# Both layers of a leaf in one on-chip array, and one copy for both layers of a step's second leaf

### What is the reference?

```python
for _ in range(DEPTH):                       # DEPTH = 4, so 16 leaves
    score = einsum('nd,nd->n', xf, node_w[cur]) + node_b[cur]
    cur = 2 * cur + 1 + (score >= 0)
leaf = cur - N_NODES
hidden = relu(einsum('nd,ldh->lnh', xf, w1) + b1) * one_hot(leaf).T    # 256 -> 64
out    = einsum('lnh,lho->no', hidden, w2) + one_hot(leaf) @ b2        # 64 -> 256
...
q, k, v = fff(x, q_...), fff(x, k_...), fff(x, v_...)
attn = softmax(q @ k.T * 256 ** -0.5)
h = h + attn @ v
```

### What was edited?

Each leaf's up pack (130 columns: two halves of the up weights, the bias, a spare column; 128 partitions) and its down weights (256 columns, of which 65 partitions are used) stand beside each other as 386 columns of one array of 128 partitions, loaded with one DMA a tree in the place of two. VectorE stages a step with two copies in the place of three: the up pack of the first leaf (128x130), and all 386 columns of the second (128x386). The first down matmul still reads the first leaf's down weights where they lie, now at `leaf * 386 + 130`. TensorE's wait ahead of the down matmuls for the third copy is gone. The host pads the down weights with zeros to 128 partitions.

```diff
-W1_TREE, W2_TREE = LEAVES * UP_PACK, LEAVES * D
+LEAF_PACK = UP_PACK + D
+W_TREE = LEAVES * LEAF_PACK
...
-        w1_sb = [over(f"w1_{t}", at, [128, W1_TREE]) for t, at in enumerate((AT_Q, AT_K, AT_SOFT))]
-        w2_sb = [over(f"w2_{t}", at, [128, W2_TREE]) for t, at in enumerate((AT_Q + W1_TREE, AT_K + W1_TREE, AT_W2))]
-        w_sb = over("w", AT_W, [128, W_BUFS, PAIR, UP_PACK])
-        w2b_sb = over("w2b", AT_W2B, [128, W_BUFS, D])
+        leaf_sb = [over(f"leaf_{t}", at, [128, LEAVES, LEAF_PACK]) for t, at in enumerate((AT_Q, AT_K, AT_SOFT))]
+        w_sb = over("w", AT_W, [128, W_BUFS, UP_PACK])
+        wb_sb = over("wb", AT_WB, [128, W_BUFS, LEAF_PACK])
...
             def load_weights(tree):
-                sp.dma_start(w1_sb[tree][:, :], w1[tree, :, :]).then_inc(w_in[tree], 16)
-                sp.dma_start(w2_sb[tree][0:UP_COLS, :], w2[tree, :, :]).then_inc(w_in[tree], 16)
+                sp.dma_start(leaf_sb[tree][:, :, :].rearrange("p l n -> p (l n)"), leaf_w[tree, :, :]).then_inc(w_in[tree], 16)
...
             def stage_weights(i):
                 tree = i // STEPS
                 if i % STEPS == 0:
-                    dve.wait_ge(w_in[tree], 32)
+                    dve.wait_ge(w_in[tree], 16)
                 if i >= W_BUFS:
                     dve.wait_ge(down_done, i - W_BUFS + 1)
                 leaves = [leaf_of(words, PAIR * i + h) for h in range(PAIR)]
-                for h in range(PAIR):
-                    nc.vector.tensor_copy(w_sb[:, i % W_BUFS, h, :], w1_sb[tree][:, bass.ds(leaves[h] * UP_PACK, UP_PACK)]
-                                          ).then_inc(w_staged, 1)
-                nc.vector.tensor_copy(w2b_sb[0:UP_COLS, i % W_BUFS, :], w2_sb[tree][0:UP_COLS, bass.ds(leaves[1] * D, D)]
-                                      ).then_inc(w_staged, 1)
+                packs = leaf_sb[tree][:, :, :].rearrange("p l n -> p (l n)")
+                nc.vector.tensor_copy(w_sb[:, i % W_BUFS, :], packs[:, bass.ds(leaves[0] * LEAF_PACK, UP_PACK)]).then_inc(w_staged, 1)
+                nc.vector.tensor_copy(wb_sb[:, i % W_BUFS, :], packs[:, bass.ds(leaves[1] * LEAF_PACK, LEAF_PACK)]).then_inc(w_staged, 1)
...
             def up(i):
                 pe.wait_ge(xsT_ready, i + 1)
-                pe.wait_ge(w_staged, 3 * i + 2)
+                pe.wait_ge(w_staged, 2 * i + 2)
...
             def down(i):
...
                 pe.wait_ge(hid_ready, i + 1)
-                pe.wait_ge(w_staged, 3 * i + 3)
                 if i >= 2:
                     pe.wait_ge(y_ready, i - 1)
                 nc.tensor.matmul(down_ps[i % 2][0:B, 0:D], hid[0:UP_COLS, i % H_BUFS, 0, :],
-                                 w2_sb[tree][0:UP_COLS, bass.ds(leaf * D, D)], start=True, stop=True, skip_group_check=True)
+                                 leaf_sb[tree][0:UP_COLS, :, :].rearrange("p l n -> p (l n)")[:, bass.ds(leaf * LEAF_PACK + UP_PACK, D)],
+                                 start=True, stop=True, skip_group_check=True)
                 nc.tensor.matmul(down_ps[i % 2][B:STEP, 0:D], hid[0:UP_COLS, i % H_BUFS, 1, :],
-                                 w2b_sb[0:UP_COLS, i % W_BUFS, :], start=True, stop=True, skip_group_check=True
+                                 wb_sb[0:UP_COLS, i % W_BUFS, UP_PACK:LEAF_PACK], start=True, stop=True, skip_group_check=True
                                  ).then_inc(down_done, 1)
```

More of the change, by code:

```diff
@@ L73 @@
 XS_BUFS, W_BUFS, XT_BUFS, H_BUFS, Y_BUFS = 10, 3, 3, 3, 3
-PLACE = W1_TREE + W2_TREE
+PLACE = W_TREE
 AT_XN = 0
@@ L79 @@
 AT_W = AT_XS + XS_BUFS * D
-AT_W2B = AT_W + -(-W_BUFS * PAIR * UP_PACK // 8) * 8
-AT_XT = AT_W2B + W_BUFS * D
+AT_WB = AT_W + -(-W_BUFS * UP_PACK // 8) * 8
+AT_XT = AT_WB + -(-W_BUFS * LEAF_PACK // 8) * 8
 AT_H = AT_XT + XT_BUFS * KD * STEP
@@ L86, with build_program @@
 AT_PROBST = AT_PROBS + W
-AT_W2 = AT_PROBST + TILES * ROWS
 BEHIND = 2 * 2 * W + 2 * GT * D + 2 * GT * 2 * ROWS + 2 * 2 * W + 2 * KD * W
-assert AT_W2 + W2_TREE <= ARENA + BEHIND and W1_TREE <= AT_W2 - AT_SOFT
+assert max(AT_SOFT + W_TREE, AT_PROBST + TILES * ROWS) <= ARENA + BEHIND
 assert PLACE >= TILES * D and AT_Q >= WT and AT_K <= WK and AT_XS <= WO
-def build_program(nc, x, weights, pos, tok, ident, cols, bo, bv, mask, mask_bias, steer, prefix, node_w, thr, iota, w1, w2, out):
+def build_program(nc, x, weights, pos, tok, ident, cols, bo, bv, mask, mask_bias, steer, prefix, node_w, thr, iota, leaf_w, out):
     f32, f32r, bf16, i32 = mybir.dt.float32, mybir.dt.float32r, mybir.dt.bfloat16, mybir.dt.int32
@@ L656, in relu @@
                     act.wait_ge(down_done, i - H_BUFS + 1)
-                for h in range(PAIR):
+                for h, staged_w in enumerate((w_sb, wb_sb)):
                     rows = slice(h * LEAF_W, (h + 1) * LEAF_W)
                     last = nc.scalar.activation(hid[0:LEAF_W, i % H_BUFS, h, :], hid_ps[i % 2][rows, 0:B], ACT.Relu,
-                                                bias=w_sb[rows, i % W_BUFS, h, KD * LEAF_W:KD * LEAF_W + 1])
+                                                bias=staged_w[rows, i % W_BUFS, KD * LEAF_W:KD * LEAF_W + 1])
                 last.then_inc(hid_ready, 1)
@@ L1322, in up @@
                 for k in range(KD):
-                    for h in range(PAIR):
+                    for h, staged_w in enumerate((w_sb, wb_sb)):
                         last = nc.tensor.matmul(hid_ps[i % 2][h * LEAF_W:(h + 1) * LEAF_W, 0:B],
-                                                w_sb[:, i % W_BUFS, h, k * LEAF_W:(k + 1) * LEAF_W],
+                                                staged_w[:, i % W_BUFS, k * LEAF_W:(k + 1) * LEAF_W],
                                                 xsT[:, i % XT_BUFS, k, h * B:(h + 1) * B], start=(k == 0), stop=(k == KD - 1),
@@ L1346, in down @@
                 if i % STEPS == 0:
-                    pe.wait_ge(w_in[tree], 32)
+                    pe.wait_ge(w_in[tree], 16)
                 leaf = leaf_of(words, PAIR * i)
                 pe.wait_ge(hid_ready, i + 1)
-                pe.wait_ge(w_staged, 3 * i + 3)
                 if i >= 2:
@@ L1488, in launch_arrays @@
     cols = np.stack([*i["L0_attn_bq"].reshape(PAIRS, 128), *i["L0_attn_bk"].reshape(PAIRS, 128), node_b], 1)
-    up = np.zeros((TREES, 128, LEAVES, UP_PACK), f)
-    w2 = np.zeros((TREES, UP_COLS, LEAVES, D), f)
+    leaf_w = np.zeros((TREES, 128, LEAVES, LEAF_PACK), f)
     for t, c in enumerate(trees):
@@ L1493, in launch_arrays @@
         for k in range(KD):
[L1494 to L1497, removed]
+            leaf_w[t, :, :, k * LEAF_W:(k + 1) * LEAF_W] = w1[:, k].transpose(1, 0, 2)
+        leaf_w[t, :, :, KD * LEAF_W] = np.tile(i[f"L0_ffn_{c}_b1"].T, (PAIR, 1))
+        leaf_w[t, :LEAF_W, :, UP_PACK:] = i[f"L0_ffn_{c}_w2"].transpose(1, 0, 2)
+        leaf_w[t, LEAF_W, :, UP_PACK:] = i[f"L0_ffn_{c}_b2"]
     bf = mybir.dt.np(mybir.dt.bfloat16)
@@ L1505, in launch_arrays @@
         thr=np.tile(thr.reshape(1, -1), (ROWS, 1)), iota=np.concatenate([B * np.arange(BLOCKS, dtype=f), np.tile(f(LEAVES) ** np.arange(DIGITS, dtype=f), CHUNKS)]).reshape(1, -1),
-        w1=up.reshape(TREES, 128, -1), w2=w2.reshape(TREES, UP_COLS, -1))
+        leaf_w=leaf_w.reshape(TREES, 128, -1))
 def kernel(**inputs):
```

### What does the profiler show before the change?

How to read it: one execution, slowest core, us unless ns; L and a number is a source line. 1 busy time by engine, 2 the same in 40 slices (tenths; PEclk the granted TensorE clock), 3 DMA queues, 4 the chain that set the end, 5 groups by cost and what they waited for, 6 DMA issues and landing times.

```text
span 610.9 us, 13652 instructions
## 1 busy us (share of the span) xinstructions
PE 568.0 (93%) x5121; PEld 473.4 (77%) x5121; DVE 334.6 (55%) x903; ACT 191.6 (31%) x461; POOL 201.2 (33%) x170
## 2 busy tenths in 40 slices
PE   4699999999999999999999999887779999999795
PEld 4689989999988998899889998775656555555584
DVE  5546263545636364544735453644805888777365
ACT  5232022201221012311221112111004878877462
POOL 0042011200321021400420039020577777777473
PEclk9799999999999999999999999997889999999799
DMA  9699100200002000000000000028637999998445
GB/s 321 253 376 389 38 1 1 92 1 2 2 0 92 1 1 1 22 25 1 2 0 2 2 2 1 1 85 214 183 93 240 289 279 312 332 289 245 125 125 180
DMA packets 49403, 70.55 MB, mean 115 GB/s; under 512 B 6169, under 2 KB 40329, under 8 KB 48761
## 3 DMA queue, kind: packets, MB, share of 16 engines
q1 hardware_dynamic: 43004, 54.54, 26.8%
q0 software_dynamic: 6336, 15.15, 8.9%
HBM read 38.34 MB, written 31.33 MB: 114 GB/s over the span
## 4 chain that ended last, share of the span: by engine, by line
PE 87%; DVE 6%; issue 3%; ACT 1%; DMA 1%; POOL 1%; DVEq 0%; ACTq 0%
PE bank L1118 18%; PE bank L1157 11%; PE bank L1107 10%; PE bank L1076 8%; PE bank L1132 7%; PE bank L1145 7%; PE bank L1353 6%; PE bank L1324 5%; PE bank L1313 4%; PE bank L1333 3%; PE bank L1406 2%; PE bank L1362 2%; PE bank L1186 2%; PE bank L1386 1%; PE bank L1174 1%
## 5 line engine op out<-in xcount | busy, mean ns | idle before, releaser
L1118 PE MATMUL bank<-sb_xT,sb_arena 128*128 128x448 f32 (+1 forms) x576 | 120.6, 356 | 2.6 <-DVE sb_v_sb L773 1.9
L1118 PEld LDWEIGHTS bank<-sb_xT,sb_arena 128*128 128x128 f32 x576 | 99.3, 190 | 11.6 <-issue 3.8
L587 ACT ACTIVATE sb_q_sb<-bank,sb_cols_sb 128x448 f32<-128x448 f32 (+1 forms) x48 | 29.0, 604 | 192.1 <-PE bank L1118 192.1
L782 DVE TENSOR_SCALAR sb_k_sb<-bank,sb_cols_sb 128x448 f32<-128x448 f32 (+1 forms) x48 | 31.0, 645 | 92.6 <-PE bank L1118 92.6
L534 POOL DMA_INDIRECT xs<-over_xn_all,sb_x_raw x66 | 62.6, 948 | 40.8 <-DVE sb_x_raw L967 20.9
L1157 PE MATMUL bank<-sb_arena,sb_pairT 128*112 128x256 f32 x528 | 73.9, 288 | 0.0
L1107 PE MATMUL bank<-sb_arena,sb_xT 128*112 128x256 f32 x528 | 69.1, 288 | 1.4 <-DVE sb_xT L766 1.4
L1157 PEld LDWEIGHTS bank<-sb_arena,sb_pairT 128*112 128x112 f32 x528 | 64.7, 175 | 6.1 <-issue 0.4
L659 ACT ACTIVATE over_hid<-bank,over_w 64x64 f32<-64x64 f32 x162 | 50.3, 310 | 60.4 <-PE bank L1324 54.4
L1107 PEld LDWEIGHTS bank<-sb_arena,sb_xT 128*112 128x112 f32 x528 | 65.3, 181 | 2.3 <-issue 1.7
L594 ACT ACTIVATE sb_pairT<-bank 128x448 fp32r<-128x448 f32 (+1 forms) x48 | 24.7, 514 | 110.4 <-PE bank L1145 110.4
(11 more groups left out here) (113 smaller groups left out, 806.3 us busy)
## 6 DMA issues: line engine op xcount, KB each, us to landing
xs<-sb_xT SPq DMA_DIRECT2D x3, 3456.0 KB, 19.7
over_xs<-xs SPq DMA_DIRECT2D x81, 128.0 KB
ys<-over_y SPq DMA_DIRECT2D x81, 128.0 KB
sb_x_raw<-x SPq DMA_DIRECT2D x11, 672.0 KB, 6.2
over_w<-w SPq DMA_DIRECT2D x6, 1040.0 KB
sb_h_all<-weights SPq DMA_DIRECT2D x9, 512.0 KB, 5.5
out<-over_out SPq DMA_DIRECT2D x5, 448.0 KB, 3.4
xs<-over_xn_all,sb_x_raw POOLq DMA_INDIRECT x66, 2.6
```

The source lines that it names most:

```text
L1118: last = nc.tensor.matmul(bank[:, 0:nt * R], in_w(at, k, 128 * j, 128, a), xT[:, b, k, 0:nt * R], start=(n == 0), stop=(n == 5))
```

### What were the times without the change?

| | |
|---|---|
| median of 3 runs | 614.33 us (613.24 to 615.1) |
| the profiled execution | 612.93 us, span 610.9 us |
| PE busy | 568.0 us (93%) |
| DVE busy | 334.6 us (55%) |
| ACT busy | 191.6 us (31%) |
| POOL busy | 201.2 us (33%) |
| chain that ended last | PE 87%, DVE 6%, issue 3% |
| HBM read, written | 38.34 MB, 31.33 MB |

### What did the forecast say?

The prediction took TensorE to set the pace of the leaf stage, with VectorE's saving nearly all off the path. It summed 614.3 - 1.2 (token copy wait) + 0.3 (wait and address) = 613.4 us, range 610.5 to 616.0.

### Faster or slower?

The edit hardly moved the run time (-0.27%).

Measured side by side, the kernel before took 613.87 us and the kernel after 612.26 us (medians of 20 runs each, one disturbed run among the latter, which the ratio leaves out): ratio 0.9973, 95% interval 0.9961 to 0.9984. In a second comparison, made later beside the experiments, it was 612.85 us against 613.61 us, ratio 0.9989 (0.9977 to 1.0001). The gain is real in the first comparison and small in both: between 0.1% and 0.3%, or 0.7 to 1.7 us.

A forecast was written before the change was run, and what follows sets the result against it.

The forecast's parts named there:

- the forecast's 1.2 us a step: Leaf stage, 81 steps: TensorE sets the pace, and a step takes about 1.2 us.
- The size of VectorE's saving: VectorE's staging in the leaf stage: falls from 822 to about 605 ns a step, 17.6 us in all, nearly all off the path.
- The credit of 1.2 us: TensorE's wait for VectorE's token copy ahead of the matmuls of line 1324: about 1.2 us of 1.8 us credited as gain.
- The loads: Weight loads, 6.2 to 9.3 MB: end at about 445 us instead of 431, before the tokens are fetched, at no cost.
- The address of the first down matmul: TensorE's longer address computation, likeliest way to a slower kernel: 0.05 us in each of 81 steps, about 618 us; slower 0.17.
- the prediction's plus 0.3 us for both: TensorE in the leaf stage: one wait a step lost and one address addition gained, set at plus 0.3 us in sum.

### Why the prediction of a small gain was right, and which of its terms were not

**The time.** Forecast was 613.4 us, 0.9 us under before, most likely within 0.3%. Measured were 612.26 us against 613.87 us (ratio 0.9973) and 612.85 us against 613.61 us (0.9989): a gain of 0.7 to 1.7 us.

**The main cause of what was gained**, as far as the runs can tell, is that VectorE's staging of the weights (its copies of a step's weights) takes 0.56 us a step in place of 0.62 us. The copy of the step's tokens out of PSUM, which stands behind it, so ends earlier, and TensorE's up matmuls wait for that token copy in some of the 81 steps: the idle time that it ended was 1.8 us before, 0.9 and 0.6 us in two profiles after. The runs below differ from the kernel after in nothing but VectorE's staging, apart from the kernel before itself (the stage is the time from the first to the last step's up matmuls, in one profiled execution each, two for the change):

| staging of a step | first staging copy to token copy, median | stage of the profiled execution | ratio to the kernel before |
|---|---|---|---|
| none | 0 | 102.15 us | 0.9944 |
| two copies (the change) | 0.56 us | 104.66 and 103.59 us | 0.9973 and 0.9989 |
| three copies (before) | 0.62 us | 104.84 us | 1 |
| three copies over the new layout | 0.62 us | 105.24 us | 0.9994 |
| two copies and a spare one | 0.65 us | 104.91 us | 0.9989 |
| same columns in four copies | 0.69 us | 108.53 us | 1.0065 |

The ends of the table are clear of noise and the middle is not: between 0.56 and 0.65 us the ratios' intervals overlap. What is shown is the mechanism, that the staging sets part of the stage, and its ceiling (3 us with all staging gone). That the change's own gain is this, and not another part of the new layout, is in part argued. For it speak the putting back of the three copies over the new layout (0.9994, interval 0.998 to 1.0009, against 0.9961 to 0.9984 in the first comparison of the change) and the idle times. The stage times lean the same way, but two executions of the same kernel differ in the stage by 1.1 us. Against it stand two runs with staging no shorter than before that also measured 0.9989 (0.998 to 0.9999), as much as the change in its second comparison: the old kernel with its load padded to 128 partitions, and the one with a spare copy. So about a tenth of a per cent may come from elsewhere, and from where is open; it is not the way from GpSimd's first scatter of tokens to the first step, which took 33.1 us in every profile, with the old loads and with the padded ones.

The mechanism can be read in the steps behind a turn of the queries, where VectorE first has a copy of 0.62 us and is then late. Before the change, and then after it (start, duration, line):

```profile
545.07 0.62 DVE L1008 COPY over_q_got<-bank 128x448 f32<-128x448 f32 x1 [0.88 <-PE bank L1362]
545.61 0.55 DVE L1000 COPY over_w<-over_w 128x130 f32 x2
545.88 0.41 DVE L1002 COPY over_w2b<-over_w 65x256 f32 x1
546.22 0.40 DVE L985 COPY over_xsT<-bank 128x256 f32<-128x256 f32 x1
...
546.67 0.45 PE L1324 MATMUL bank<-over_xsT,over_w 128*64 128x64 f32 x8 [0.24 <-DVE over_xsT L985]
```

```profile
545.72 0.62 DVE L1004 COPY over_q_got<-bank 128x448 f32<-128x448 f32 x1 [0.76 <-PE bank L1358]
546.26 0.22 DVE L998 COPY over_w<-over_leaf 128x130 f32 x1
546.40 0.35 DVE L999 COPY over_wb<-over_leaf 128x386 f32 x1
546.67 0.42 DVE L983 COPY over_xsT<-bank 128x256 f32<-128x256 f32 x1
...
547.14 0.27 PE L1320 MATMUL bank<-over_xsT,over_w 128*64 128x64 f32 x1
```

From the start of the query copy to the start of the next up matmuls it is 1.60 us before (546.67 - 545.07) and 1.42 us after (547.14 - 545.72). This is the turn that gained most. There are six such turns, and in two of them the stretch was longer after the change; all six together took 8.95 us before and 8.73 us after (8.75 us in the second profile). So the turns hold some 0.2 us, and the gain is not gathered in them. With the staging left out the six took 7.79 us. The median step lasted 1.27 us before, 1.26 and 1.24 us in the two profiles after, and 1.19 us without staging, so the staging costs a little in ordinary steps too. TensorE, busy 98 to 99 of 100 us, set most of the pace, as forecast; the forecast's 1.2 us a step was low, 104.84 us in 80 steps are 1.31 us.

**The size of VectorE's saving: this step failed.** The prediction summed mean durations: 260 + 260 + 302 ns against 260 + 345 ns, so 217 ns a step and 17.6 us in all. But copies without a wait between them overlap in the records: the next starts 0.14 us after a 130-column copy that itself lasts 0.22 us. And the copy of 386 columns took 416 ns, not 345. From start to start one slot of 0.14 us is gone, and the last slot, up to the token copy, grew from 0.20 to 0.28 us. The staging so fell from 0.62 to 0.56 us, 0.06 us a step or about 5 us in all, and VectorE's busy time in 100 us of the stage by 3.0 us (79.0 to 76.0). The Trainium skill, "VectorE: DVE Perf Modes", section "The TRN2 errata — SBUF-src ops pay a fixed extra latency per instruction", gives a copy between places in SBUF 58 cycles at 0.96 GHz plus its columns divided by the perf mode's multiplier, which is 2 for float32 in the same page's section "The perf-mode tier table". By it three copies would be an estimated 450 ns and two 389 ns, one fixed part of 60 ns less. The trace agrees with the difference, 0.06 us, and nearly with the spacing of the 130-column copies, 0.14 us against an estimated 128 ns; the recorded durations of single copies are longer, 0.22 us.

**The credit of 1.2 us: right in size, partly by luck.** It was two thirds of the 1.8 us in which TensorE stood idle ahead of its up matmuls with VectorE as the releaser, and the prediction gave no working for the two thirds. The idle time did fall by 0.9 and 1.2 us in the two profiles. But that row is not the ceiling: with the staging gone the kernel was 3.0 us faster. A late copy also costs time that the profile doesn't show as such idle time: with four copies a step the idle time was about 2 us more than after the change, and the stage 4 to 5 us longer. The credit escaped the error in the saving (217 ns a step in place of 60) only because it was taken from the idle time alone.

**The loads: no cost, as forecast, but the forecast time for them was wrong.** The prediction had the old loads end at about 431 us and 3.1 MB more, at 213 GB/s, at about 445 us, still ahead of the tokens. Both were wrong. The old loads' last packet started at 437.7 us (the slices still show 235 GB/s at 434 us), and the new loads' at 435.5 us. Between 424 and 428 us the old down weights, 65 partitions wide, moved at 206 GB/s; the padded array moves at 443. The last two columns are the DMA share and GB/s, before and then after:

```profile
424.00:428.00 4.00, 3.10 (x13) 2.15 (x12) 1.58 (x6) 0.00 (x0) 0.00 (x0) 0.50 0.88 206
```

```profile
424.00:428.00 4.00, 3.11 (x12) 2.21 (x13) 1.08 (x4) 0.00 (x0) 0.00 (x0) 0.50 1.04 443
```

With the padding alone added to the kernel before, its slices too went to 324 to 529 GB/s, and packets of the same 16384 bytes took a median of 0.61 us where they had taken 1.14 us. So the same bytes took about twice the time in a load of 65 partitions. The Trainium skill, "SBUF — State Buffer", section "Door 1: The DMA port swizzle", has partitions 0 to 63 reach only half of the 16 ports through which DMA enters; by that a load of 65 partitions would run at about half the rate of one of 128, and the trace agrees, 206 against 443 GB/s. Neither rate mattered to the start of the steps: GpSimd's scatter of the first tree went on, at 944 ns and 0.3 us of issue for each of 22 tiles, until about 459 us.

**The address of the first down matmul: not the way to a slower kernel.** The prediction feared 0.05 us in each step. TensorE's queue for that line, before and after:

```profile
L1353 PEldq FUSED_REGOPS  x81: 46/46/46, 465.9 to 571.0; - x81
```

```profile
L1348 PEldq FUSED_REGOPS  x81: 55/55/55, 466.5 to 571.2; - x81
```

The added sum costs 9 ns a step (46 to 55 ns), 0.7 us at most if none of it is hidden, and not 50 ns. No run took it away alone, so what of it reaches the end stays open, as does what the dropped wait gives back: the prediction's plus 0.3 us for both is neither shown nor refuted.

### What carries over to other kernels?

Value a merge of back-to-back copies by the time from one start to the next, not by the durations in the groups: here it was 0.06 us a step and not 0.22. The idle time ahead of a bounding engine is not the ceiling of what its supplier costs; a run without the supplier's work is (3.0 us here, against 1.8 us of idle), and it tells early whether a change of these copies is worth making. And padding a load from 65 to 128 partitions nearly doubled its bytes and cost no time here: the loads were over no later, and more than 20 us before the tokens were fetched.

### What did the runs show of the hardware that was not expected?

- Three copies of 128 to 130 columns lasted 0.50 us together, 0.14 us from start to start, though each is recorded with about 0.23 us.
- The first and the second copy of a step were 0.28 us apart at the median, where the copy is recorded with about 0.23 us and the next pieces follow after 0.14 us. The second leaf's address is computed between them; a spare copy put in there, with the first leaf's address, started after 0.14 us.
- The dependence on staging is uneven: 0.13 us more a step (four copies in place of two) lengthened the stage by 4 to 5 us and 0.10 us more (a spare copy) by 0.3 to 1.3 us, while taking away all 0.56 us shortened it by only 1.4 to 2.5 us. Why is not shown.
